# x as fp32 chunks on SyncE's queue with ScalarE narrowing them, and a later place for mask sums, evictions and column sums

### Which function is being tuned?

```python
# x: [2, 4096, 4096] fp32; weight, mask: [4096, 4096]; mask holds int32 0/1
block_mask = mask.reshape(128, 32, 128, 32).astype(float32).sum(axis=(1, 3)) > 0
elem_mask  = repeat(repeat(block_mask, 32, axis=0), 32, axis=1)
x = layernorm(x + einsum('bsk,nk->bsn', x, weight * elem_mask))
# weight_packed: one byte of two 4-bit weights in each int32
w = (unpack4(weight_packed).reshape(4096, 4096) - zero_point) * scale
x = layernorm(x + einsum('bsi,oi->bso', x, w) + bias)
```

### What was edited?

x is no longer cast in the transfer by GpSimd's queue. SyncE's queue brings 32 fp32 chunks of 128x1024 into six places of `h` that are not yet in use, behind 8 masks and 6 weight halves; two weight halves and two masks stand before the last four chunks. ScalarE narrows each chunk into `xa`. In the first product the masks of a round now come as four and the weights as four, and VectorE's list has evictions between the mask sums; `block_sums` and `expand` stand inside the second half of each odd block. `unpack(0)` and `tree(0)` stand behind the loop. In the second product `column_sums` stands one tile later.

```diff
--- before.py
+++ after.py
@@ -32,7 +32,7 @@
 
 SEQ = [(ob, tt) for ob in range(6) for tt in range(NT)] + \
       [(ob, tt) for tt in range(NT) for ob in (6, 7)]
-XPIECES = 8
+XS = 6
 
 
 def _perm(d):
@@ -59,7 +59,7 @@
     t_cst = nc.dram_tensor("cst", [128, 400], BF16, kind="ExternalInput")
     t_out = nc.dram_tensor("out", [SC, D], F32, kind="ExternalOutput")
 
-    xT_r = t_xT.ap().rearrange("(g i p) s -> g p i s", i=C // XPIECES, p=128)
+    xT_r = t_xT.ap().rearrange("(c p) s -> c p s", p=128)
 
     with ExitStack() as st_:
         E = st_.enter_context
@@ -105,6 +105,13 @@
         U = bf32[:, 5632:6144]
         stg = [bf32[:, 0:2048], bf32[:, 2048:4096]]
 
+
+        hf32 = h.bitcast(F32)
+
+        def xland(c):
+            o = (4 + 2 * (c % XS)) * CS // 2
+            return hf32[:, o: o + SC]
+
         ident = cst[:, 0:128]
         esel = cst[:, 128:256]
         dmask = cst[:, 256:384]
@@ -120,7 +127,7 @@
 
 
         q_cst = sem("q_cst")
-        q_x = [sem("q_x%d" % i) for i in range(XPIECES)]
+        q_x = [sem("q_x%d" % i) for i in range(XS)]
         q_m = [sem("q_m%d" % i) for i in range(3)]
         q_w = [sem("q_w%d" % i) for i in range(3)]
         q_pk = sem("q_pk")
@@ -128,6 +135,7 @@
         q_out = [sem("q_out%d" % i) for i in range(2)]
 
         s_one = sem("s_one")
+        s_xc = sem("s_xc")
         s_red = sem("s_red")
         s_bs = sem("s_bs")
         s_z = sem("s_z")
@@ -210,26 +218,32 @@
                     e.dma_start(out=d, in_=bass.AP(t, HW * ob, [[0, 128], [1, HW]])
                                 ).then_inc(q_sl[k], 16)
 
-            for n in range(4):
+            def load_x(c):
+                if c >= XS:
+                    e.wait_ge(s_xc, c - XS + 1)
+                e.dma_start(out=xland(c), in_=xT_r[c]).then_inc(q_x[c % XS], 16)
+
+            for n in range(8):
                 load_mask(n)
-            for n in range(4):
+            for n in range(6):
                 load_w(n)
-            for n in range(4, 8):
-                load_mask(n)
-            load_w(4)
-            load_w(5)
+            for c in range(28):
+                load_x(c)
             load_w(6)
             load_w(7)
-            for n in range(8, 14):
-                load_mask(n)
-            for i in range(3, C):
-                if i + 1 < C:
-                    load_w(2 * i + 2)
-                    load_w(2 * i + 3)
-                if (i + 4) // 2 < NP:
-                    n = 4 * ((i + 4) // 2) + 2 * (i % 2)
+            load_mask(8)
+            load_mask(9)
+            for c in range(28, C):
+                load_x(c)
+            load_mask(10)
+            load_mask(11)
+            for n in range(8, 12):
+                load_w(n)
+            for t in range(3, NP):
+                for n in range(4 * t, 4 * t + 4):
                     load_mask(n)
-                    load_mask(n + 1)
+                for n in range(4 * t, 4 * t + 4):
+                    load_w(n)
             for ob in range(NB):
                 load_slices(ob)
             for tt in range(NT):
@@ -243,10 +257,6 @@
 
         @blk.gpsimd
         def _(e):
-            for g in range(XPIECES):
-                n = C // XPIECES
-                e.dma_start(out=xa[:, n * SC * g: n * SC * (g + 1)].rearrange(
-                    "p (i s) -> p i s", s=SC), in_=xT_r[g]).then_inc(q_x[g], 16)
             for ob in range(NB):
                 if ob == 0:
                     e.wait_ge(s_red, 64)
@@ -418,39 +428,42 @@
 
             e.memset(ones[:], 1.0).then_inc(s_one, 1)
             e.memset(epsc[:], 1e-5).then_inc(s_one, 1)
-            for n in range(4):
+            for n in range(5):
                 reduce_mask(n)
             block_mask(0)
+            for n in range(5, 8):
+                reduce_mask(n)
             mult(0)
+            block_mask(1)
             mult(1)
-            for n in range(4, 8):
-                reduce_mask(n)
-            block_mask(1)
             mult(2)
             mult(3)
-            for n in range(8, 14):
-                reduce_mask(n)
+            reduce_mask(8)
+            reduce_mask(9)
             evict(0)
             evict(1)
-            for i in range(3, C):
-                evict(i - 1)
-                if i == 3:
-                    block_mask(2)
-                if i % 2 == 0 and (i + 2) // 2 < NP:
-                    block_mask((i + 2) // 2)
-                if i + 1 < C:
-                    mult(i + 1)
-                if (i + 4) // 2 < NP:
-                    n = 4 * ((i + 4) // 2) + 2 * (i % 2)
-                    reduce_mask(n)
-                    reduce_mask(n + 1)
-                if i == 4:
-                    e.memset(bass.AP(h, 128, [[C * CS, 128], [TS, C * NT], [1, 1]]),
-                             1.0).then_inc(s_hone, 1)
-                if i == 29:
-                    unpack(0)
-                if i == 30:
-                    tree(0)
+            reduce_mask(10)
+            reduce_mask(11)
+            block_mask(2)
+            evict(2)
+            mult(4)
+            evict(3)
+            mult(5)
+            e.memset(bass.AP(h, 128, [[C * CS, 128], [TS, C * NT], [1, 1]]),
+                     1.0).then_inc(s_hone, 1)
+            for t in range(3, NP):
+                reduce_mask(4 * t)
+                reduce_mask(4 * t + 1)
+                evict(2 * t - 2)
+                reduce_mask(4 * t + 2)
+                reduce_mask(4 * t + 3)
+                block_mask(t)
+                mult(2 * t)
+                evict(2 * t - 1)
+                mult(2 * t + 1)
+            unpack(0)
+            tree(0)
+            evict(C - 2)
             evict(C - 1)
             for n, (ob, tt) in enumerate(SEQ):
                 if ob == 0:
@@ -482,12 +495,21 @@
         @blk.scalar
         def _(e):
             e.dma_start(out=cst[:], in_=t_cst.ap()).then_inc(q_cst, 16)
-            for t in range(NP):
+
+            def expanded(t):
                 e.wait_ge(s_eps, t + 1)
                 if t >= 2:
                     e.wait_ge(s_mul, 4 * t - 4)
                 e.copy(em[:, 128 * (t % 2): 128 * (t % 2 + 1)],
                        ps[7][:, 0:128]).then_inc(s_em, 1)
+
+            expanded(0)
+            expanded(1)
+            for c in range(C):
+                e.wait_ge(q_x[c % XS], 16 * (c // XS + 1))
+                e.copy(xa[:, SC * c: SC * (c + 1)], xland(c)).then_inc(s_xc, 1)
+            for t in range(2, NP):
+                expanded(t)
 
             def tree_cast(ob):
                 e.wait_ge(s_tree, 3 * ob + 3)
@@ -565,8 +587,7 @@
                 expand(t)
 
             for c in range(C):
-                if c % (C // XPIECES) == 0:
-                    e.wait_ge(q_x[c // (C // XPIECES)], 16)
+                e.wait_ge(s_xc, c + 1)
                 for v in range(3):
                     if c == 0:
                         e.wait_ge(s_mul, 2 * v + 2)
@@ -577,9 +598,7 @@
                         if c == C - 1:
                             mm.then_inc(s_acc, 1)
             for v in range(3, C):
-                t = (v + 2) // 2
-                if v % 2 == 0 and t < NP:
-                    block_sums(t)
+                t = (v + 1) // 2
                 for hf in range(2):
                     k = 2 * v + hf
                     e.wait_ge(s_ev, k - 5)
@@ -588,15 +607,16 @@
                             e.wait_ge(s_mul, 2 * v + 1)
                         if hf == 0 and ci == 16:
                             e.wait_ge(s_mul, 2 * v + 2)
+                        if hf == 1 and v % 2 == 1 and t < NP:
+                            if ci == 0:
+                                block_sums(t)
+                            if ci == 8:
+                                expand(t)
                         mm = e.matmul(ps[k % 6][:, :], wcols(v, c),
                                       xa[:, SC * c + HW * hf: SC * c + HW * (hf + 1)],
                                       start=(ci == 0), stop=(ci == C - 1))
                         if ci == C - 1:
                             mm.then_inc(s_acc, 1)
-                    if hf == 0 and v % 2 == 0 and t < NP:
-                        expand(t)
-                    if v == 3:
-                        (block_sums, expand)[hf](2)
             for n, (ob, tt) in enumerate(SEQ):
                 if n >= 3:
                     e.wait_ge(s_t1, n - 2)
@@ -634,9 +654,9 @@
                             mm.then_inc(s_p, 1)
                 if ob == 0 and tt == 0:
                     column_sums(0)
-                if ob < 6 and tt == 2:
+                if ob < 6 and tt == 3:
                     column_sums(ob + 1)
-                if ob == 6 and tt == 0:
+                if ob == 7 and tt == 0:
                     column_sums(7)
 
     return nc
```

### Where does the old version spend its time?

The page is one execution under the profiler, slowest core; times in us unless marked ns, Lnnn a source line. Parts: engine busy times, 40 slices in busy tenths (PEclk is TensorE's granted clock), DMA queues, the critical chain, the costliest instruction groups (busy, mean ns, idle before and its releaser), DMA issues.

```text
span 1104.2 us, 11872 instructions; the slowest of 8 cores (1098.2 to 1104.2 us)
## 1 busy us (share of the span) xinstructions
PE 940.1 (85%) x4639; PEld 439.1 (40%) x4688; DVE 653.0 (59%) x715; ACT 45.3 (4%) x65; POOL 10.5 (1%) x20
## 2 busy tenths in 40 slices
PE   0037387999999999999994998989989898989994
PEld 0013133444444444444452553444434343434442
DVE  3444027777777777775625456574655556575554
ACT  0000000000000000000001000000000000001111
POOL 2000000000000000000000000000000000000000
PEclk9999697999999999999997999999999999999997
DMA  9999909999999999999332402104041302303335
GB/s 241 277 278 277 257 4 304 286 308 302 299 307 307 296 302 306 291 308 213 84 44 24 39 24 24 21 29 39 29 39 29 37 7 35 28 29 124 138 138 210
DMA packets 29766, 174.93 MB, mean 158 GB/s; under 512 B 2960, under 2 KB 3088, under 8 KB 10256
## 3 DMA queue, kind: packets, MB, share of 16 engines
q1 hardware_dynamic: 24192, 157.30, 43.4%
q0 software_dynamic: 5376, 16.78, 13.5%
q10 hardware_dynamic: 144, 0.10, 0.1%
HBM read 190.94 MB, written 16.78 MB: 188 GB/s over the span
## 4 chain that ended last, share of the span: by engine, by line
PE 76%; DVE 10%; DMA 7%; issue 3%; another core or an unknown queue 2%; ACT 2%; DVEq 0%; SPq 0%; ACTq 0%; POOLq 0%
PE ps L591 36%; PE ps L619 32%; PE ps L574 4%; DMA mring<-maskn 3%; DMA wring<-wt 2%; DVE mring L334 2%; DMA mring<-pk 2%; ACT mring L494 1%; PE ps L624 1%; DVE crbf L268 1%; PE ps L630 1%; DVE xa L400 1%; DVE wbf L396 1%; DVE wbf L386 1%
## 5 line engine op out<-in xcount | busy, mean ns | idle before, releaser
L591 PE MATMUL ps<-xa,wbf 128*128 128x512 bf16 x1756 | 389.1, 381 | 1.9
L591 PEld LDWEIGHTS ps<-xa,wbf 128*128 128x128 bf16 x1792 | 174.7, 98 | 208.9 <-issue 3.8
L619 PE MATMUL ps<-mring,h 128*128 128x512 fp8e3 x768 | 190.8, 383 | 0.0
L619 PE MATMUL ps<-wring,h 128*128 128x512 fp8e3 x768 | 174.6, 382 | 0.0
L268 DVE TENSOR_REDUCE crbf<-mring 128x64 bf16<-128x2048 int32 x64 | 143.9, 2281 | 42.2 <-DMA mring<-maskn 42.1
L293 DVE TENSOR_TENSOR wbf<-wring,em 128x2048 bf16<-128x2048 f32 x62 | 139.3, 2285 | 20.6 <-DMA wring<-wt 11.4
L305 DVE TENSOR_TENSOR h<-ps,xa 128x512 bf16<-128x512 f32 x64 | 43.7, 690 | 152.9 <-PE ps L591 115.9
L386 DVE SCALAR_TENSOR_TENSOR wbf<-ps,wring 128x512 f32<-128x512 f32 x64 | 44.2, 690 | 147.4 <-PE ps L619 126.7
L619 PE MATMUL ps<-wbf,h 128*128 128x512 fp8e3 x512 | 116.4, 383 | 0.0
L619 PEld LDWEIGHTS ps<-wring,h 128*128 128x128 bf16 x768 | 75.2, 99 | 91.0 <-issue 4.1
L619 PEld LDWEIGHTS ps<-mring,h 128*128 128x128 bf16 x768 | 74.9, 99 | 85.7 <-issue 2.8
(11 more groups left out here) (55 smaller groups left out, 261.8 us busy)
## 6 DMA issues: line engine op xcount, KB each, us to landing
mring<-maskn SPq DMA_DIRECT2D x64, 1024.0 KB, 11.0
wring<-wt SPq DMA_DIRECT2D x64, 1024.0 KB, 12.0
out<-wbf SPq DMA_DIRECT2D x16, 1024.0 KB, 5.3
xa<-xT POOLq DMA_DIRECT2D x8, 1024.0 KB, 85.3
mring<-pk POOLq DMA_DIRECT2D x8, 1024.0 KB, 15.6
wring<-scr SPq DMA_DIRECT2D x8, 256.0 KB, 3.2
wring<-bir SPq DMA_DIRECT2D x8, 256.0 KB, 3.6
wbf<-zpr SPq DMA_DIRECT2D x8, 256.0 KB, 4.1
```

The costliest lines, as they stand in the source:

```text
L591: mm = e.matmul(ps[k % 6][:, :], wcols(v, c), xa[:, SC * c + HW * hf: SC * c + HW * (hf + 1)], start=(ci == 0), stop=(ci == C - 1))
L619: mm = e.matmul(ps[n % 3][:, :], hw, qf[ob % 3][:, qo: qo + HW], start=(c == 0), stop=(c == C - 1))
```

### What were the times without the change?

| what | us |
|---|---|
| time before, median of 3 runs (1104.82 to 1105.32) | 1105.08 |
| the profiled execution's own time | 1105.96 |
| its span on the slowest core (other cores 1098.2 to 1102.8) | 1104.2 |
| TensorE busy | 940.1 |
| VectorE busy | 653.0 |
| ScalarE busy | 45.3 |
| first matmul of block 3 (L591) | 148.06 |
| first matmul of the second product (L619) | 563.04 |
| eight transfers of x, median from issue to landing | 85.3 |
| last three evictions of the first product, one each half block | 549.50, 556.40, 563.31 |
| ScalarE's activation of 128x2048 | 2.10 |

### What did the forecast say?

The first product was taken to bound the kernel until about 563 us and the second after it, both waiting on TensorE. The terms summed as 1105 - 25 - 7 + 7 - 28 = 1052 us, range 1033 to 1077.

### What happened to the run time?

Faster: a run takes 7.0% less time than it did.

The changed kernel takes 1026.94 us (median of 4 runs, 1026.78 to 1027.83), the kernel before 1104.95 on the same chip: a ratio of 0.9296 (0.928 to 0.9312), 78 us less. Some executions, of the kernel before as well, show a lower granted clock and take longer: all ratios here are of the fast ones alone, while a time in us is the median of all executions of a kernel.

What follows compares the result with a forecast made beforehand.

Steps and rivals of the forecast that it cites:

- Start: Start of the first product: only 34 MiB stand before x's last chunk, so block 3 starts near 123 us; 25 us gained.
- Blocks 3 to 4: First product: with block masks expanded inside block 3, the 9.7 us before block 4 shrink to 2 to 4; 7 us gained.
- Stalls because fewer masks and weights lie ahead in the rings: First product: tighter rings of masks and weights make TensorE stall; 7 us taken back, the product ending near 538 us.
- Second product: Column sums one tile later: six short waits for the cast vanish, the long one halves; about 28 us gained, tail unchanged.
- The forecast's way to a slower kernel: First product: mask ring full 4 us in 13 rounds, x at 200 GB/s, no second-product gain; 1112 us; slower chance 0.04.

### Why the time fell further than predicted

**The main cause.** Two things of about equal size make the 78 us: in the second product the column sums stood too early in TensorE's in-order list, and in the first product block 3 and block 4 started late. With the column sums one tile later and nothing else changed, the kernel took 0.9646 of its time (0.9631 to 0.9662), 38.8 us less. The rest, 39 us by the difference, comes from the first 180 us of the first product: block 3 starts 28.7 us earlier and block 4 another 10.1. It is won by order in four lists (what SyncE's queue brings ahead of x, evictions on VectorE, block sums on TensorE, masks and weights in rounds), and not by the new way of x: with x cast in the transfer by GpSimd's queue as before, SyncE's queue held until x was there, and everything else of the change, the kernel took 0.9285 (0.9268 to 0.9302) beside 0.9296 (0.928 to 0.9312) for the change itself.

Point by point:

- *Start: x lands sooner because less is queued ahead of it; forecast 25 us.* Right, and a little small (28.7): block 3 begins at 119.36 us, forecast 123. 34 MiB ahead of the last chunk at 302 GB/s gave 118 us; the last chunk's cast began at 116.75. ScalarE took 1.045 us for a chunk, half of 2.10 as estimated, and kept up. (Before, the queues had read 27 MiB of masks and weights by 135 us, a little more than the forecast's 25.) But the reason given, that less stands ahead of x, is only half of it. With masks held back until x had landed, and no other edit, x was there at 110.6 us and the kernel gained only 12.3 us (0.9888), because block 3 then waited 16.8 us for an eviction that stood behind six mask sums in VectorE's list. The changed kernel has two sums ahead of it.
- *Blocks 3 to 4: the 9.7 us of TensorE's wait between them shrink, since masks are spread inside block 3; forecast 7 us.* It was 10.1: the 9.72 us wait fell to nothing, since the product for block 4 runs while block 3's second half does. The forecast put the whole wait down to ScalarE's copy and VectorE's product. That was half of it: in the kernel before, two mask sums followed the product, and the block sums of round 3, which stood ahead of block 4, waited for them.

```profile
167.13 4.47 DVE L268 TENSOR_REDUCE crbf<-mring 128x64 bf16<-128x2048 int32 x2
...
171.86 0.19 PE L536 MATMUL ps<-cst_s,crbf 128*128 128x8 bf16 x2 [9.72 <-DVE crbf L268]
```

- *Stalls because fewer masks and weights lie ahead in the rings, forecast 7 us lost.* This term was too large. From block 4 to the second product the kernel took 391.0 us before and 392.6 after: 1.7 us. The waits of TensorE for mask sums in this stretch are 3.4 us after; against them stands the first half of block 4, which before ran for 9.91 us at a lowered clock behind the 9.72 us wait, and for about 7 after. TensorE is busy 98.73 of 100 us in the steady stretch, 99.47 before. The stalls I feared do appear when the new orders are put in only in part: with masks held and evictions first, but block sums still ahead of even blocks, TensorE waited 10.8 us there, and 15.7 us with round 2 alone moved into block 3 and the mask sums 12 and 13 behind the product for block 4. Moving the block sums of all rounds into the odd blocks took that wait away (0.9484 to 0.9404). That the place of the block sums, which the forecast had counted for blocks 3 to 4 alone, also kept the loss small in the changed kernel is likely, but no run takes it back there.
- *Second product: the column sums one tile later, so that six short waits for ScalarE's cast go and a long one halves; forecast 28 us.* This step failed, and it is the largest miss: 41.9 us in the profiles, 38.8 with the column sums alone. Two things were mis-sized. The idle time went from 39.8 to 5.5 us, so 34.3 were won and not 28: the six short waits make 39.7 - 16.0 = 23.7 us, which with half of the long one are 31.7 already, so that the forecast's 28 do not follow from its own terms; and the long one, 16.02 us, left 5.48 and not half. And 7.3 us more came from the clock, which the sum put at nothing without a reason. After a wait of 4.33 us TensorE's granted clock was 0.69 in the next 5 us, a mix of its levels of 1.2 and 2.4 GHz, and 1.00 in the 5 after those; over the whole product it was 0.97 before and is 1.00 after. The Trainium skill, in "TensorE: Matmul & The Clock Gate", section "What's actually happening", says that the lower clock is the default state and that activity releases it; by that rule a removed wait can pay twice. The trace agrees for six of the seven waits; behind the seventh, of 3.82 us, the clock stayed at 1.00 and there was nothing more to win.

The failed sum: -25 - 7 + 7 - 28 = -53; measured by the same stretches: -28.7 - 10.1 + 1.7 - 41.9 = -79.0. More than half of the difference of 26 us, 13.9, is the second product. The forecast's way to a slower kernel, at 1112 us, does not follow from its terms either: 4 us in each of 13 rounds and 30 us more for x are 82 us lost, and with 25 and 7 gained the sum would be 1155. Neither loss came: the waits for mask sums were 3.4 us in all, and between 44.8 and 95 us x and what came with it landed at 330 GB/s, where that way had supposed 200.

How the parts add, each row with the edits of those above it, x always by GpSimd's queue until the last:

| kernel | ratio to before |
|---|---|
| column sums one tile later | 0.9646 |
| masks held back until x has landed | 0.9529 |
| evictions of blocks 0 and 1 ahead of the mask sums | 0.9441 |
| block sums and expansion of all rounds inside the odd blocks, mask sums 12 and 13 behind the product for block 4 | 0.9404 |
| the change's own orders throughout (rounds of four masks and four weights, VectorE's list to match): all of the change but x | 0.9285 |
| x as fp32 chunks: the change | 0.9296 |

The last step of order, 0.0119 or 13 us, was not split further. In the profiles 9.9 us of it lie before the second product (539.44 against 529.53 us), with a wait of 4.15 us for the weights of block 5 and a half block of 9.59 us behind it, and 4.3 us behind that point. How it divides between the order of the transfers, VectorE's list, and the place of `unpack(0)` and `tree(0)` behind the loop stays open. So does whether any one step alone would pay: the held masks alone gave 12.3 us, and round 2 inside block 3, together with the later mask sums 12 and 13, cost 0.0043 as long as the block sums of round 3 stood ahead of block 4.

### What carries over to other kernels?

A wait in one engine's list hides the next one behind it: before counting an earlier arrival as gain, go through the lists of all engines for what stands between it and the first work that uses it, and price that too. Small helper matmuls (sums, expansions) belong at the latest place that still serves their reader, since ahead of that they block the whole engine. A removed TensorE wait of a few microseconds is worth its idle time and, where the clock falls, the slow matmuls behind it; take both from windows around each such wait, since one of seven here had no dip behind it.

### What did the hardware show that was not expected?

The queue that casts in the transfer was no slower as a reader. Up to 135 us before, SyncE's queue brought 28.31 MB and GpSimd's landed 7.84 MB of bf16, which are 15.68 MB read as fp32: 44.0 MB, 326 GB/s. In the changed kernel 36.77 MB came in 117 us, 314 GB/s, all but 0.13 MB of it by SyncE's queue. GpSimd's queue alone is seen in the changed kernel with x cast in the transfer: from 95 to 110 us SyncE's queue stood still, and GpSimd's landed 2.42 MB, 161 GB/s, which are 323 GB/s read. The landed bytes alone (269 against 314 GB/s) would have told the opposite, because a cast transfer counts here by what it writes: all of x, 16.78 MB of fp32, appears as 8.39 MB.

VectorE ran no ready eviction ahead of mask sums that still waited for their transfers: in the kernel before with the masks held back and nothing else changed, the eviction of block 0, ready at 121.6 us, ran at 137.5, behind the mask sum of 135.31. The Trainium skill, in "PSUM — Partial Sum Buffer", section "Engine vs sequencer instructions", calls VectorE's queue strictly first in, first out; the trace agrees, at a price of 16.8 us.
